# First phase of a graph network kernel: lists loaded first, pieces fetched from two queues, prefix sums and ranks on VectorE

### What does this kernel compute?

```python
def mp_layer(x, src, dst, ea, W, b):             # layer 0, three times, batchnorm between
    m = concatenate([x[dst], x[src], ea], axis=1) @ W.T + b
    return relu(segment_sum(m, dst, n))
# layer 1: tmp = relu(concatenate([h[src], w], 1) @ W1 + b1)
#          relu(concatenate([h, segment_sum(tmp, dst)], 1) @ W2)
# layer 2: segment_sum((h * deg_out**-0.5)[src], dst) * deg_in**-0.5
# layer 3: segment_sum(h[src], dst)
```

### What does the change do?

The sorted list's 81 rows are the first loads of the sync queue, and their cast, minima and maxima come first on VectorE. The two short loads of the last index rows are issued by ScalarE. ScalarE does its twelve counts without a break, and VectorE does the two copies of the transposed indices that ScalarE did between them. The starts are made ahead of the window keys. The first six pieces are fetched by the sync queue, ahead of the fill of the record table and the edge attributes, and the last six by ScalarE's queue. The schedule and the weight copies move up into the time before the pieces are in. The running sum over the 35 places is made by VectorE and no longer by GpSimd, the reduction over 25 blocks becomes six additions that halve the row, and GpSimd makes two address tables ahead of time. The gate on the caps is made after the window loop. Some small tiles get other places in AT, so that the pieces don't overlay them.

```diff
+        def fetch(eng, js):
+
+            eng.wait_ge(starts_ready, 1)
+            at = {j: ctx.enter_context(eng.register(f"start_{j}")) for j in js if j}
+            eng.load(list(at.values()), starts[0:1, min(at):max(at) + 1])
+            for j in js:
+                span = slice(0, WE) if j == 0 else ds(eng.snap(at[j], min_val=0, max_val=E - WE), WE)
+                eng.dma_start(src_w[:, j * LI:(j + 1) * LI], src[span].rearrange("(p i) -> p i", i=LI)).then_inc(fetched, 16)
+                eng.dma_start(dst_w[:, j * LI:(j + 1) * LI], dst[span].rearrange("(p i) -> p i", i=LI)).then_inc(fetched, 16)
+                eng.dma_start(ea_w[:, 3 * j * LI:3 * (j + 1) * LI],
+                              ea3[span, :].rearrange("(p i) k -> p (i k)", i=LI)).then_inc(fetched, 16)
...
         @block.sync
         def _(sp):
+            sp.dma_start(dn2[1:GR, :], dst[2 * GE - SHIFT:E].rearrange("(r e) -> r e", e=2 * GE)).then_inc(dn2_in, 16)
+            sp.dma_start(dn2[0:1, SHIFT:2 * GE], dst[0:2 * GE - SHIFT].rearrange("(r e) -> r e", r=1)).then_inc(dn2_in, 16)
             for nat, all_ in ((dnat, dst), (snat, src)):
                 sp.dma_start(nat[1:HR, 0, :], all_[0:(HR - 1) * SE].rearrange("(r e) -> r e", e=SE)).then_inc(idx_in, 16)
                 sp.dma_start(nat[:, 1, :], all_[(HR - 1) * SE:FS * SE].rearrange("(r e) -> r e", e=SE)).then_inc(idx_in, 16)
-            sp.wait_ge(idx_pads, 2)
-            for nat, all_ in ((dnat, dst), (snat, src)):
-                sp.dma_start(nat[0:1, 0, 0:REM], all_[FS * SE:E].rearrange("(r e) -> r e", r=1)).then_inc(idx_in, 16)
-            sp.dma_start(dn2[1:GR, :], dst[2 * GE - SHIFT:E].rearrange("(r e) -> r e", e=2 * GE)).then_inc(dn2_in, 16)
-            sp.dma_start(dn2[0:1, SHIFT:2 * GE], dst[0:2 * GE - SHIFT].rearrange("(r e) -> r e", r=1)).then_inc(dn2_in, 16)
...
+            fetch(sp, range(0, HB))
             sp.wait_ge(pads_ready, 1)
...
-            fetch()
...
-            for h in range(2):
-                pool.wait_ge(before_ready, h + 1)
-                for i in range(LI - 1):
-                    if i:
-                        pool.wait_ge(cum_step, h * (LI - 2) + i)
-                    last = g.tensor_tensor(cum[:, h, i + 1, :], cum[:, h, i, :], ohq[:, h, i, :], ALU.add)
-                    last.then_inc(cum_step if i < LI - 2 else cum_ready, 1)
+            pool.wait_ge(ohq_ready, 1)
+            g.tensor_scalar(third_, tab_j, -2.0, float(PER - 2 - SLOT_ROWS), ALU.mult, ALU.add).then_inc(ahead_ready, 1)
+            g.tensor_tensor(t1_, q_f, q_f, ALU.add).then_inc(ahead_step, 1)
+            pool.wait_ge(ahead_step, 1)
+            g.tensor_tensor(t1_, t1_, tab_a, ALU.add).then_inc(ahead_ready, 1)
             leave(pool, 1)
...
             chain = Chain(act, act_step)
+            act.wait_ge(idx_pads, 2)
+            for nat, all_ in ((dnat, dst), (snat, src)):
+                act.dma_start(nat[0:1, 0, 0:REM], all_[FS * SE:E].rearrange("(r e) -> r e", r=1)).then_inc(idx_in, 16)
             act.wait_ge(dn2_ready, 1)
 
             def count(js):
@@ -725,12 +724,9 @@
                     chain.link(a.activation(junk2, dn2f, ACT.Sign, bias=tab_s[:, j:j + 1], scale=-2.0, accum_out=cnt[:, j:j + 1]))
 
             act.wait_ge(tables, NTAB)
-            count(range(0, 5))
-            for k, col in enumerate((dstf, srcf)):
-                act.wait_ge(idx_T, k + 1)
-                a.copy(col.rearrange("p (b x) -> p b x", b=2), psum[:, 2 * k:2 * k + 2, 0:2 * NS]).then_inc(idx_copied, 1)
-            count(range(5, JA))
+            count(range(0, JA))
             act.sem_inc(counted, 1)
+            fetch(act, range(HB, JA))
...
+            pe.wait_ge(jm_ready, 1)
+            for c in range(4):
...
+            last.then_inc(w_T, 1)
 
             pe.wait_ge(counted, 1)
...
-            dve.wait_ge(idx_in, 96)
-            v.tensor_copy(dnf, dnat).then_inc(idx_f32, 1)
-            v.tensor_copy(snf, snat).then_inc(idx_f32, 1)
             dve.wait_ge(dn2_in, 32)
             dve.wait_ge(tables, NTAB)
             v.tensor_copy(dn2f, dn2).then_inc(dn2_ready, 1)
-            dve.wait_ge(idx_f32, 1)
-            dve.wait_ge(tables, NTAB)
-            a1 = chain.start(v.tensor_reduce(dmm[:, 0:2], dnf, X, ALU.min))
-            link(v.tensor_reduce(dmm[:, 2:4], dnf, X, ALU.max))
...
-            dve.wait_ge(idx_copied, 2)
+            dve.wait_ge(idx_in, 96)
+            v.tensor_copy(dnf, dnat).then_inc(idx_f32, 1)
+            v.tensor_copy(snf, snat).then_inc(idx_f32, 1)
+            dve.wait_ge(idx_f32, 1)
+            dve.wait_ge(tables, NTAB)
+            a1 = chain.start(v.tensor_reduce(dmm[:, 0:2], dnf, X, ALU.min))
+            link(v.tensor_reduce(dmm[:, 2:4], dnf, X, ALU.max))
+            v.tensor_tensor(diag, ident[0:HR, 0:HR].unsqueeze(1).to_broadcast([HR, 4, HR]),
+                            dmm.unsqueeze(2).to_broadcast([HR, 4, HR]), ALU.mult).then_inc(diag_ready, 1)
+
+            for k, col in enumerate((dstf, srcf)):
+                dve.wait_ge(idx_T, k + 1)
+                last = chain.start(v.tensor_copy(col.rearrange("p (b x) -> p b x", b=2), psum[:, 2 * k:2 * k + 2, 0:2 * NS]))
+            chain.after(last)
...
+            dve.wait_ge(counts_sum, 1)
+            link(v.tensor_scalar(cap_row, psum[0:1, 6, 0:JA - 1], 0.5, float(NG * GE // 2), ALU.mult, ALU.add))
+            v.tensor_scalar(starts[:, 1:JA], cap_row, float(E - WE), None, ALU.min).then_inc(starts_ready, 1)
...
-            dve.wait_ge(counts_sum, 1)
-            link(v.tensor_scalar(cap_row, psum[0:1, 6, 0:JA - 1], 0.5, float(NG * GE // 2), ALU.mult, ALU.add))
-            v.tensor_scalar(starts[:, 1:JA], cap_row, float(E - WE), None, ALU.min).then_inc(starts_ready, 1)
+            dve.wait_ge(jm_T, 1)
+            for c in range(4):
+                v.tensor_copy(schedj[:, :, :].rearrange("p (r a) k -> p r (a k)", a=2)[:, :, c], psum[0:1, 5, c * GR:(c + 1) * GR])
+            dve.wait_ge(w_T, 1)
+            both = psum[0:D + EX, 7, 3 * D:6 * D].rearrange("p (l f) -> p l f", l=3)
+            link(v.memset(Wall[D:D + EX, :, 0:2, :], 0.0))
+            link(v.tensor_copy(Wall[0:D, :, 0, :], both[0:D]))
+            link(v.tensor_copy(Wall[0:D, :, 1, :], psum[0:D, 7, 0:3 * D].rearrange("p (l f) -> p l f", l=3)))
+            link(v.tensor_copy(Wall[:, :, 2, :], both))
...
             for h in range(2):
-                dve.wait_ge(cum_ready, h + 1)
+                dve.wait_ge(before_ready, h + 1)
+                for i in range(LI - 1):
+                    link(v.tensor_tensor(cum[:, h, i + 1, :], cum[:, h, i, :], ohq[:, h, i, :], ALU.add))
                 link(v.tensor_tensor(cum[:, h], cum[:, h], ohq[:, h], ALU.mult))
-                link(v.tensor_reduce(rank.rearrange(hj, h=2, i=LI)[:, h], cum[:, h].rearrange("p i (q j) -> p i j q", j=HB), X, ALU.add))
+                link(v.tensor_tensor(fold[:, :, 0:12 * HB], cum[:, h, :, 0:12 * HB], cum[:, h, :, 12 * HB:24 * HB], ALU.add))
+                link(v.tensor_tensor(fold[:, :, 0:6 * HB], fold[:, :, 0:6 * HB], fold[:, :, 6 * HB:12 * HB], ALU.add))
+                link(v.tensor_tensor(fold[:, :, 0:3 * HB], fold[:, :, 0:3 * HB], fold[:, :, 3 * HB:6 * HB], ALU.add))
+                link(v.tensor_tensor(fold[:, :, 0:HB], fold[:, :, 0:HB], fold[:, :, HB:2 * HB], ALU.add))
+                link(v.tensor_tensor(fold[:, :, 0:HB], fold[:, :, 0:HB], fold[:, :, 2 * HB:3 * HB], ALU.add))
+                link(v.tensor_tensor(rank.rearrange(hj, h=2, i=LI)[:, h], fold[:, :, 0:HB], cum[:, h, :, 24 * HB:25 * HB], ALU.add))
...
-            a2 = chain.start(v.tensor_scalar(third_, tab_j, -2.0, float(PER - 2 - SLOT_ROWS), ALU.mult, ALU.add))
-            link(v.scalar_tensor_tensor(out=t1_, in0=q_f, scalar=2.0, in1=tab_a, op0=ALU.mult, op1=ALU.add))
+            dve.wait_ge(ahead_ready, 2)
...
-            dve.wait_ge(jm_T, 1)
-            for c in range(4):
-                v.tensor_copy(schedj[:, :, :].rearrange("p (r a) k -> p r (a k)", a=2)[:, :, c], psum[0:1, 5, c * GR:(c + 1) * GR])
-            dve.wait_ge(cap_sum, 1)
...
-            dve.wait_ge(w_T, 1)
...
             leave(dve, 1)
...
             dve.load([inner], trips_w)
+            dve.wait_ge(cap_sum, 1)
+            ok, thr, far_off = gate[:, 0:1], gate[:, 1:2], gate[:, 2:3]
...
+            link(v.tensor_scalar(thr, ok, float(JA * P - 99999), 99999.0, ALU.mult, ALU.add))
+            link(v.tensor_scalar(far_off, ok, -10000.0, 10000.0, ALU.mult, ALU.add))
```

More of the change, by code:

```diff
@@ L277, in build @@
         dstf = early(17530, CS * NS, Q)
[L278 to L282, removed]
+        mnx = early(4600, NS + 1, Q)
+        mxs = early(4804, NS, Q)
+        slack = early(5008, 4 * NS, Q).rearrange("p (k t) -> p k t", k=4)
+        grid = early(5820, NS + 1, Q)
+        based = early(6024, NS + 1, Q)
         ohq = early(19090, 2 * HQ * LI // 2, Q).bitcast(F16).rearrange("p (h i x) -> p h i x", h=2, i=LI)
@@ L298, in build @@
```

(33 more changed lines are left out.)

### What did one profiled run look like?

One profiled execution on the slowest core, in us unless ns is written; L12 is line 12 of the kernel. 1 busy time (PEld: TensorE's weight loads), 2 busy tenths in 40 slices (PEclk: granted clock), 3 DMA queues, 4 the chain that ended last, 5 costly groups with the idle time before them and its releaser, 6 DMA issues. The chain is left out here.

```text
span 1516.9 us, 34132 instructions
## 1 busy us (share of the span) xinstructions
PE 1085.4 (72%) x11786; PEld 858.8 (57%) x11787; DVE 1040.3 (69%) x3776; ACT 690.4 (46%) x1823; POOL 927.5 (61%) x970
## 2 busy tenths in 40 slices
PE   1021999999995985967953777776676767766968
PEld 0010666656664984967931566555565655545967
DVE  3347999999993663653243988788888878945342
ACT  3101999999991631904312443444344434422010
POOL 2063887777777777777307777777777777740000
PEclk9965999999995795976955877688767768856989
DMA  3210222222222410000013433333343334231001
GB/s 90 34 29 5 24 27 26 28 28 26 27 21 56 137 37 9 8 7 5 3 22 41 81 77 72 74 69 66 71 78 68 66 70 79 65 93 29 1 1 22
DMA packets 206008, 67.15 MB, mean 44 GB/s; under 512 B 183018, under 2 KB 188318, under 8 KB 205498
## 3 DMA queue, kind: packets, MB, share of 16 engines
q1 hardware_dynamic: 178045, 48.46, 15.4%
q0 software_dynamic: 27776, 16.30, 8.5%
q10 hardware_dynamic: 18, 0.21, 0.0%
HBM read 55.15 MB, written 11.79 MB: 44 GB/s over the span
## 5 line engine op out<-in xcount | busy, mean ns | idle before, releaser
L680 POOL DMA_INDIRECT records_by_cell<-tail x420 | 456.7, 1087 | 127.9 <-issue 127.9
L701 POOL DMA_INDIRECT AT<-msgsrc,tail x425 | 413.6, 973 | 187.9 <-issue 128.1
L1110 PE MATMUL psum<-arena,AT 125*128 125x192 bf16 x3125 | 266.5, 250 | 30.5 <-ACTq L393 29.8
L1110 PEld LDWEIGHTS psum<-arena,AT 125*128 125x128 bf16 x3125 | 264.4, 100 | 32.6 <-ACTq L393 30.2
L1473 DVE TENSOR_SCALAR arena<-arena 128x500 bf16<-128x500 f16 x808 | 252.4, 351 | 0.4
L1028 PE MATMUL psum<-arena 128*125 128x500 bf16 x808 | 215.9, 389 | 12.0 <-DVE arena L1475 12.0
L754 ACT ACTIVATE arena<-tabs,arena 128x125 f16<-128x125 f16 x404 | 135.8, 384 | 56.6 <-DVEq L393 56.6
L1225 PE MATMUL psum<-tail,arena 108*128 108x256 bf16 x154 | 36.1, 325 | 128.2 <-issue 116.2
L1028 PEld LDWEIGHTS psum<-arena 128*125 128x125 bf16 x808 | 94.8, 137 | 47.1 <-DVE arena L1475 12.8
L768 ACT CAST AT<-psum 125x500 f32 x202 | 115.2, 570 | 4.6 <-PE psum L1028 3.3
L1475 DVE TENSOR_SCALAR arena<-tabs,arena 128x125 bf16<-128x125 f16 x404 | 113.8, 282 | 0.0
(11 more groups left out here) (319 smaller groups left out, 1883.2 us busy)
## 6 DMA issues: line engine op xcount, KB each, us to landing
AT<-rows_by_cell SPq DMA_DIRECT2D x77, 250.0 KB
AT<-msgsrc,tail POOLq DMA_INDIRECT x430
records_by_cell<-tail POOLq DMA_INDIRECT x420
tail<-in_edge_attr_dram SPq DMA_DIRECT2D x201, 32.0 KB
at_back<-AT SPq DMA_DIRECT2D x1, 3456.2 KB
AT<-at_back SPq DMA_DIRECT2D x1, 3456.2 KB
records_by_cell<-arena SPq DMA_DIRECT2D x1, 1600.0 KB, 10.2
arena<-records_by_cell SPq DMA_DIRECT2D x16, 100.0 KB
```

The costliest lines, as they stand in the source:

```text
L680: g.indirect_dma_start(recS, bass.IndirectOffsetOnAxis(idxs[:, n:n + 1], 0), recb[:, j % 2, 5 * i:5 * i + 5], None).then_inc(moved[j % 2], 16)
L701: g.indirect_dma_start(msg[:, u, i, :], None, msgsrc, bass.IndirectOffsetOnAxis(srcs[:, k % (BR * BATCH), i:i + 1], 0)).then_inc(gathered[ ...
L1110: last = mm(bank(j % G, 3 * D, Q), at3[:, b, j * P:j * P + Q], zs[:, b, :, :].rearrange("p k f -> p (k f)"), start=(b == 0), stop=(b == NB ...
```

### How long did it take before?

| what | us |
|---|---|
| median of 3 runs | 1520.8 |
| the profiled execution's own time | 1518.6 |
| its span in the trace | 1516.9 |
| busy: PE, DVE, POOL, ACT | 1085.4, 1040.3, 927.5, 690.4 |
| index rows issued; the fifth issue lasts | from 0.80; 8.17 |
| ScalarE's counts | 24.0 to 43.3 |
| VectorE's key operations from `srcf` | 33.1 to 39.0 |
| VectorE's window keys and gate | 39.1 to 46.3 |
| 36 issues of the pieces on the sync queue | 49.2 to 67.7 |
| records, one-hot rows on VectorE | 69.3 to 82.5 |
| prefix sums and ranks, both halves | 84.6 to 132.1 |
| addresses, schedule, gate, weights, barrier | 132.1 to 143.4 |
| window loop, 143.4 to 560: PE, DVE, ACT busy | 392.13, 367.25, 351.09, granted clock 0.93 |
| 560 to 760: PE busy | 155.81, granted clock 0.78 |

### What was expected?

One chain ahead of the window loop's barrier was taken as the bound, its savings passing on one to one. Starts 12.2, pieces 8.9, prefix sums 14.3 and tail 4.8 sum to 40.2: 1520.8 becomes 1481 us, 8 in 10 between 1472 and 1491.

### Did it help?

Run time went down by 2.8%.

The changed kernel takes 1479.5 us (median of 4 runs, 1474.0 to 1481.4) where the kernel before takes 1520.8 (1519.9 to 1520.9). The ratio is 0.9724, 95% interval 0.9696 to 0.9751: 41 us less. The profiled execution took 1480.9 us.

What follows compares the result with a forecast made beforehand.

Steps and rivals of the forecast that it cites:

- a chain 40.2 us shorter: First phase, up to the window loop: four stretches of one chain shorten by 40.2 us in sum, 1520.8 to about 1481.
- two table operations: End of the first phase: they leave the last 11.4 us with schedule, gate and weight copies, together 4.8 us less.
- Starts: Span start to start positions: lists first, counts end near 30 us, VectorE limits, starts near 34.4, 12.2 us less.
- The risk that the lists land late: Way to the starts: the lists loaded first might arrive late, costing up to 5 us.
- Pieces: Starts to data: 36 issues 0.51 us apart made 22.7 us; two queues of 18 make about 13.8, 8.9 less.
- The risk that both queues share one issuing rate: Fetch of the pieces: two queues might issue no faster than one, giving 9 us back.
- Running sums and pick: Prefix sums: VectorE additions at 0.28 us, 9.5 a half, product 3.0, folds 4.0; 47.5 becomes 33.2, 14.3 less.
- Tail: Last 11.4 us ahead of the window loop: copies, gate and two table operations leave it, 4.8 us less.
- perhaps hidden: Near the end of the window loop: the gate's 1.7 us returns there, but may not show.
- The way to a slower kernel: Window loop: TensorE's clock falls from 0.93 to 0.78 with less idle before, adding about 75 us, near 1555; slower: 0.02.

Runs made afterwards that it cites:

- the repeated profile: The changed kernel run once more with no edit, against its own runs of the kernel before: 1478.7 us, ratio 0.9724.

### Why was the prediction right?

**The main cause, shown.** The forecast was 1481 us by a chain 40.2 us shorter; measured were 1479.5 us and a chain 39.7 shorter. Everything ahead of the window loop hangs on one chain, and all engines meet at a barrier behind it. The loop started at 143.4 us before and at 103.8 and 102.6 in two profiled executions after, 40 us earlier, for a gain of 41.3 us in the medians. Four parts of the change put back one at a time cost 14.9 us (running sums and pick), 9.7 (one queue for the pieces), 9.7 (the way to the starts) and 4.7 (schedule, gate and weights at the end). They add up to 39.0, or 41.5 when each is taken against the kernel before of its own set, and the delays of the loop's start, 15.7, 9.2, 11.2 and 4.2, to 40.3. So the parts act one after the other, and none is hidden or given back by another by more than about 2 us, the spread of the runs. The two table operations that GpSimd took over, some 0.8 us of the forecast, are in none of the four.

**Starts, forecast 12.2 us less.** They came 11.2 less: 46.5 to 35.3. The step that was a little off is the time at which the index rows are in. It was taken from the kernel before, 22.0 us; with the lists ahead of them they came at 23.1, and at 22.9 in the repeated profile (22.2 with this part put back). The rest holds: counts end at 29.1, forecast near 30, and VectorE's operations, 6.0 and 6.0 us where 6.2 and 6.0 were forecast, set the end. The risk that the lists land late, priced at up to 5 us, did not come true: they were cast at 10.0 us, and what that waited for was GpSimd's tables.

**Pieces, forecast 8.9 less.** Measured 9.0, 22.8 to 13.8, and 12.8 in the repeated profile. The reading was that the pace of issues sets the fetch, about half a microsecond each in a queue, and that two queues issue side by side. With all 36 in one queue the wait was 22.6 us again, although nothing stood ahead of them. The risk that both queues share one issuing rate is answered by the same numbers. Some 10 us of other VectorE work was to hide in the wait; 9.8 did, and 3.9 us of waiting were left.

**Running sums and pick, forecast 47.5 to 33.2.** Measured 47.9 to 33.4, from ScalarE's first row of sums; the 47.5 counted from the first addition, 0.4 us later. (The forecast's terms, twice 9.5, 3.0 and 4.0, add up to 33.0 and not 33.2, which changes nothing.) An addition of 150 elements was put at 0.28 us from two sizes of other operations, and took 0.27 to 0.29 (34 in 9.2 and 9.7 us); product and folds were put at 7.0 and took 7.0. What the forecast didn't see is why the kernel before was slow in its second half: GpSimd needed 20.0 us there and 17.4 in the first, because VectorE's product ran beside it, and GpSimd made only 2 additions in the 3.15 us of the product. The forecast's figure for both halves, 47.5, had this in it unnamed. With the additions back on GpSimd and the folds kept, the second half of the additions took 21.7 us and the kernel 1494.4, as slow as with the reduction (1493.6). So the folds gain hardly anything without the move of the additions: 1.3 us of the chain, and nothing in the kernel's time. With the move they should be worth 6.2 us of the 14.5, by an estimate from 7.15 us for a reduction and 4.1 for the folds, each twice on VectorE's chain, and the move alone some 8; no run had the additions on VectorE and the reduction kept.

**Tail, forecast 4.8 less with 1.7 perhaps returning.** Measured 4.8 less ahead of the barrier, 11.4 to 6.6. Behind the window loop VectorE's first operation came 313.0 us after the loop's start on average with the gate late, and 312.1 and 312.2 with it early, so about 0.9 came back there. By the load of x that follows it is no longer seen: 321.1 to 323.0 us, mean 322.0, with the gate late, and 321.4 and 322.2 with it early. The "perhaps hidden" of the forecast holds within the spread.

**The way to a slower kernel did not happen.** The fear was that TensorE would get a lower clock in the window loop once less idle time precedes it. The granted clock over that stretch was 0.98 before and 0.98 after, and the stretch took 322.2 and 322.3 us. Over the 416.6 us from the loop's start that the forecast went by, which reach past the loop's end, TensorE was busy for 392.1 us before and 393.4 after, at a granted clock of 0.93 in both.

**What stays open.** The record stage took 566.6 us before, 569.8 and 568.9 in two profiles of the changed kernel, and 566 to 568 in the kernels with one part back. In the profiled pair it is 3.2 us longer and the other stretches behind the first phase are 1.3 shorter in all, which makes the 1.9 us by which the spans differ less than the loop's start; what the record stage depends on was not tried. The changed kernel ranged from 1474.0 to 1481.4, the kernel before from 1519.9 to 1520.9 beside it, but from 1517.4 to 1522.4 in the later sets, so a wider spread of the changed kernel is not shown. The medians differ by 41.3 us and the profiled spans by 37.8; that the forecast met the median within 1.5 us is partly luck, as the spread is of that size.

### What carries over to other kernels?

Where a phase ends in a barrier, follow its one chain from the first load to the barrier and price each link by itself; 40 us came out of four stretches of one chain here, and each could be priced ahead of time, to about 1 us, from durations in the trace. Small transfers in one queue cost their number times the pace of issue, and a second queue halves that as long as the data are small: 36 transfers of 17.5 and 52.5 KB took 0.52 us each to issue, and 22.6 us became 13.8. When work moves from GpSimd to VectorE, count also what the two engines took from each other before the move: six folding additions instead of a reduction save 3.1 us a half by their durations, but saved 1.3 in all while the additions stayed on GpSimd.

### What was not expected of the hardware?

- An addition on GpSimd (128x150 in 16 bits) came every 0.50 us beside an idle or a reducing VectorE, every 0.70 us beside VectorE's folding additions, and only twice in 3.1 us beside its 5250-element product; the longest single addition lasted 2.97 us against a median of 0.44.
- The sync queue stalls 8.2 or 8.3 us in one issue near the start in both kernels, but not at the same place: at its fifth transfer before (at 4.0 us) and at its seventh after (at 6.1 us). With the two loads of the list ahead of them, the index rows were in only 1.1 us later (0.9 in the repeated profile).
- Of 34 chained additions on VectorE the first half took 9.7 us and the second 9.2; in the first, TensorE and GpSimd were at work beside it; which of them cost the 0.5 us was not tried.
